# Self-attention of a decoder layer in eight half-query stages, with query operands and half of the constant rows drained by ScalarE

## The edit

Each group is worked in two stages, one for each half of the queries (512 of them), so there are eight stages of eight key tiles with four score chunks each. The jobs ahead of the first scores are those of one stage, 40 in place of 80; the side jobs of the seven other stages run beside the stage before. All in all there are as many max, bias and query jobs as before, and twice as many constant-row jobs of half the size. The constant rows of a stage must be in place before the stage begins: seven hand-overs in place of three.

Query operands are no longer drained by VectorE: ScalarE copies the bank to `q_wide` and GpSimd multiplies it by the mask into `q_blk`. Of the two constant-row jobs of a stage VectorE copies one and ScalarE the other; ScalarE does these copies in its own order, between exponentials. The side jobs' banks are therefore released by three semaphores. `probs` has four buffers of half the size, `v_ext` has two, and the products with values of a tile are made in one piece after the third chunk of the next tile.

```diff
-def near_range(J):
-    return max(0, P * J - KREL), min(S, P * J + P + KREL)
-def score_plan(J):
-    lo, hi = near_range(J)
+def near_range(J, c):
+    a, b = c * CHUNK, (c + 1) * CHUNK
+    lo, hi = max(a, P * J - KREL), min(b, P * J + P + KREL)
+    return (lo, hi) if lo < hi else (a, a)
...
+    biased = sorted({p[0] for p in plan if p[2] == "bias"})
+    slots = [[p for p in plan if p[0] in biased]] if biased else []
+    return slots + [[p for p in plan if p[0] == n] for n in range(NCH) if n not in biased]
...
+    cut = next(n for n in range(len(plan) + 1) if len({p[0] for slot in plan[:n] for p in slot}) >= len(SCORE_BANKS))
+    return slots[:cut] + pieces + slots[cut:]
...
+STAGES = 2 * NG
+TILES = STAGES * NT
 UNITS = G * NT
 SET = 4
-FIRST_JOBS = 5 * UNITS // 2
-BIAS_DONE = FIRST_JOBS - 2 * SET
-QUERY_JOBS = 2 * G
+HSET = NT // 2
+QUERY_AT = ((1, 1), (1, 3), (2, 1), (2, 3))
+FIRST_JOBS = 5 * UNITS // 4
+LEAD = 3
+QUERY_JOBS = G
 CHUNK = 512
-NCH = G * S // CHUNK
+NCH = G * CHUNK // 512
+NBUF = 4
...
-    for u in range(0, UNITS, SET):
+    for u in half_units(0):
...
-    for hg in range(1, NG):
-        for u in range(0, UNITS, SET):
-            plan += [("bias", hg, u + n, 0) for n in range(0, SET, 2)]
+    for s in range(1, STAGES):
+        for x, u in enumerate(half_units(s % 2)):
+            plan += [("bias", s, u + n, 0) for n in range(0, SET, 2)]
             for n in range(SET):
-                plan += [("max", hg, u + n, c) for c in range(2)]
-                if u + SET == UNITS:
-                    plan.append(("query", hg, n, 0))
-            if u == 0 and hg > 1:
-                plan += [("query", hg - 1, g, 1) for g in range(G)]
-        plan += [("rows", hg, w, 0) for w in range(2)]
-    plan += [("query", NG - 1, g, 1) for g in range(G)]
+                plan += [("max", s, u + n, c) for c in range(2)]
+                if (x, n) in QUERY_AT:
+                    plan.append(("query", s, QUERY_AT.index((x, n)), 0))
+        plan += [("rows", s, w, 0) for w in range(2)]
     return plan
...
+def by_scalar(job):
+    return job[0] == "query" or (job[0] == "rows" and job[2] == 1)
...
-        return kind != "query" or i > bias_end[(hg - 1) * NT + (7 if c else 4)]
+        return job[0] != "query" or i >= first_of[max(0, job[1] - 1) * NT]
...
-        probs = sbs("probs", [P, 2, NCH * CHUNK], F32)
+        probs = sbs("probs", [P, NBUF, NCH * 512], F32)
...
+            def spread_queries(s):
+                for g in range(G):
+                    n = s * G + g
+                    dst, src, mask = query_operands(q_wide[:, n % 2, :], g, s % 2)
+                    pool.wait_ge(wide_ready, n + 1)
+                    pool.tensor_tensor(dst, src, mask, ALU.mult).then_inc(wide_used, 1)
+                    pool.wait_ge(wide_used, n + 1)
+            spread_queries(0)
...
+            def side_copies(chunks):
+                for k, (kind, s, u, c) in enumerate(JOBS):
+                    if READY_CHUNKS[k] != chunks or not EMPTIED[k][0]:
+                        continue
+                    act.wait_ge(side_ready, k + 1)
+                    if kind == "query":
+                        n = s * G + u
+                        act.wait_ge(wide_used, n - 1)
+                        act.activation(q_wide[:, n % 2, :], side_bank(k), ACT.Copy).then_inc(wide_ready, 1)
+                    else:
+                        src, hg = side_bank(k).bitcast(BF16), s // 2
+                        for g in range(2):
+                            at = (hg * G + 2 * u + g) * S + s % 2 * CHUNK
+                            ins = act.activation(q_rows[0:CROWS, at:at + CHUNK], src[CPITCH * g:CPITCH * g + CROWS, 0:CHUNK], ACT.Copy)
+                        ins.then_inc(side_taken, 1)
+            def exps(s):
+                for T in range(s * NT, (s + 1) * NT):
                     for c in range(NCH):
-                        n = (hg * NT + J) * NCH + c
+                        n = T * NCH + c
+                        side_copies(n)
+                        if c == 0:
+                            act.wait_ge(probs_used, T + 1)
                         act.wait_ge(scores_ready, n + 1)
-                        act.activation(probs[:, J % 2, c * CHUNK:(c + 1) * CHUNK],
+                        act.activation(probs[:, T % NBUF, c * 512:(c + 1) * 512],
                                        ps[:, SCORE_BANKS[n % len(SCORE_BANKS)], :], ACT.Exp).then_inc(scores_used, 1)
...
-                    elif kind == "query":
-                        dst, src, mask = query_operands(src, u, c)
-                        dve.tensor_tensor(dst, src, mask, ALU.mult).then_inc(side_used, 1)
                     else:
-                        copy_rows(hg, u, src).then_inc(side_used, 1)
-                for done in range(NG - 1):
+                        copy_rows(s, src).then_inc(side_used, 1)
...
+            def const_rows(s):
+                c = s % 2
+                val, top = r_val[:, :, rows_of(c), :], units_of(key_max[:, :], c)
                 def part(n):
-                    return r_part[:, :, :, n * NH:(n + 1) * NH].rearrange("p i g j -> p g i j")
-                r(hg, 1, dve.tensor_tensor(key_max[:, :], half_max[:, :, 0], half_max[:, :, 1], ALU.max))
-                r(hg, 2, dve.scalar_tensor_tensor(key_max[:, :], key_max[:, :], -GUARD_ROOM, bias_max[:, :], ALU.add, ALU.add))
-                dve.wait_ge(far_step, (hg + 1) * FAR_STEPS)
-                r(hg, 3, dve.tensor_tensor(r_val[:, :, :, :], r_val[:, :, :, :], per_key(key_max[:, :]), ALU.subtract))
+                    return r_part[:, rows_of(c), :, n * NH:(n + 1) * NH].rearrange("p i g j -> p g i j")
+                r(s, 1, dve.tensor_tensor(top, units_of(half_max[:, :, 0], c), units_of(half_max[:, :, 1], c), ALU.max))
+                r(s, 2, dve.scalar_tensor_tensor(top, top, -GUARD_ROOM, units_of(bias_max[:, :], c), ALU.add, ALU.add))
+                dve.wait_ge(far_step, (s + 1) * FAR_STEPS)
+                r(s, 3, dve.tensor_tensor(val, val, per_key(key_max[:, :], c), ALU.subtract))
                 for n in range(NPART):
-                    r(hg, 4 + 2 * n, dve.tensor_copy(part(n), r_val[:, :, :, :]))
+                    r(s, 4 + 2 * n, dve.tensor_copy(part(n), val))
                     if n < NPART - 1:
-                        r(hg, 5 + 2 * n, dve.tensor_tensor(r_val[:, :, :, :], r_val[:, :, :, :], part(n), ALU.subtract))
-            def copy_rows(hg, w, src):
+                        r(s, 5 + 2 * n, dve.tensor_tensor(val, val, part(n), ALU.subtract))
...
+            def copy_o(s):
+                hg, c = s // 2, s % 2
+                dve.wait_ge(probs_used, (s + 1) * NT + NBUF)
+                dve.tensor_copy(o_grp[:, hg, c * CHUNK:(c + 1) * CHUNK], ps[:, OB + c, :]).then_inc(o_copied, 1)
...
+            def rows_job(out, c, w):
+                for i in range(HSET):
+                    mm = pe.transpose(out.bitcast(BF16)[:, i * P:(i + 1) * P],
+                                      r_part[:, c * HSET + i, w * 2:w * 2 + 2, :].rearrange("p g s -> p (g s)"), identb[:, :])
                 return mm
...
+                        taken, count = EMPTIED[k - len(SIDE)]
+                        other = wide_ready if JOBS[k - len(SIDE)][0] == "query" else side_taken
+                        pe.wait_ge(other if taken else side_used, count)
...
+                    if s == 0 and at == 0 and stage > 0 and J == 0:
+                        k = job_place("rows", stage)
+                        pe.wait_ge(side_used, EMPTIED[k - 2][1])
+                        pe.wait_ge(side_taken, EMPTIED[k - 1][1])
                     if first and number >= len(SCORE_BANKS):
                         pe.wait_ge(scores_used, number - len(SCORE_BANKS) + 1)
                     if kind == "bias":
+                        if J == first_near(stage % 2):
+                            pe.wait_ge(wide_used, (stage + 1) * QUERY_JOBS)
```

More of the change, by code:

```diff
@@ L100, in score_plan @@
                 n = min(b - i, 512 - pos % 512)
-                plan.append((pos // S, pos % S // 512, pos % 512, "far", g, i, n))
+                plan.append((pos // 512, pos % 512, "far", g, i, n))
                 i += n
                 pos += n
-    halves = [range(max(0, P * J + w * HALF - KREL), min(S, P * J + (w + 1) * HALF + KREL), B16) for w in range(2)]
+    halves = [range(max(lo, P * J + w * HALF - KREL), min(hi, P * J + (w + 1) * HALF + KREL), B16) for w in range(2)]
     for pair in zip_longest(*halves):
@@ L109, in score_plan, with far_column, value_plan @@
                 pos = (i - lo) * G
-                plan.append((pos // S, pos % S // 512, pos % 512, "bias", w, i, 1))
+                plan.append((pos // 512, pos % 512, "bias", w, i, 1))
     return plan
[L114 to L130, removed]
+def far_column(J, c, g, i):
+    lo, hi = near_range(J, c)
+    width = CHUNK - (hi - lo)
+    i = i - c * CHUNK
+    return (hi - lo) * G + g * width + (i if i < lo - c * CHUNK else i - (hi - lo))
```

(135 more changed lines are left out.)

130 lines of the change are left out of this document (71 added, 59 removed).

## The computation

```python
# x: (1, 1024, 128); H = 16, D = 8, K = 64
qkv = q @ in_proj_weight.T + in_proj_bias
qh, kh, vh = ...                      # (b, h, l, d) each
qh = qh / math.sqrt(d)
scores = jnp.einsum('bhid,bhjd->bhij', qh, kh)
rel = jnp.clip(pos[None, :] - pos[:, None], -K, K) + K
bias_r = jnp.einsum('bhid,rd->bhir', qh, rel_pe)
bias = jnp.take_along_axis(bias_r, jnp.broadcast_to(rel[None, None], (b, h, l, l)), axis=-1)
attn = jax.nn.softmax(scores + bias, axis=-1)
out = jnp.einsum('bhij,bhjd->bhid', attn, vh)
x = _layernorm(x + (out @ out_w.T + out_b))
x = _layernorm(x + xattn(ctx_768, x, mask))
x = _layernorm(x + ffn(x))
```

## Where the time went without the edit

| what | before |
| --- | --- |
| median of 3 runs | 538.98 us (538.74 to 540.71) |
| profiled execution | 539.23 us, span 537.5 us |
| TensorE matmul busy | 434.9 us (81%) |
| VectorE busy | 365.9 us (68%) |
| ScalarE busy | 239.4 us (45%) |
| GpSimd busy | 79.2 us (15%) |
| TensorE on the chain that ended last | 68% of the span |
| VectorE on that chain | 18% |

### Profiler output for the unedited kernel

The page is one execution under the profiler, slowest core; times in us unless marked ns, Lnnn a source line. Parts: engine busy times, 40 slices in busy tenths (PEclk is TensorE's granted clock), DMA queues, the critical chain, the costliest instruction groups (busy, mean ns, idle before and its releaser), DMA issues.

```text
span 537.5 us, 10580 instructions
## 1 busy us (share of the span) xinstructions
PE 434.9 (81%) x4240; PEld 228.7 (43%) x4240; DVE 365.9 (68%) x718; ACT 239.4 (45%) x422; POOL 79.2 (15%) x79
## 2 busy tenths in 40 slices
PE   5446737999999999899996899966899999974361
PEld 3211205555545555455553576554433344322131
DVE  2759995888878888688897421025455766649795
ACT  2301104445545554455543556611487666630342
POOL 2323240000200002000020000002403324411001
PEclk9568766999999999999998899976799999985565
DMA  5697800000000000000000000000000000000001
GB/s 127 170 192 182 205 12 1 1 2 3 1 2 1 2 2 1 1 3 1 3 1 1 2 2 2 2 1 0 0 9 0 9 11 11 8 7 0 1 0 40
DMA packets 10985, 13.74 MB, mean 26 GB/s; under 512 B 4892, under 2 KB 8573, under 8 KB 10365
## 3 DMA queue, kind: packets, MB, share of 16 engines
q1 hardware_dynamic: 10941, 13.11, 10.4%
HBM read 10.91 MB, written 2.20 MB: 24 GB/s over the span
## 4 chain that ended last, share of the span: by engine, by line
PE 68%; DVE 18%; issue 6%; ACT 3%; POOL 2%; DMA 1%; POOLq 0%; SPq 0%; DVEq 0%; ACTq 0%
PE ps L1611 12%; PE ps L1470 11%; PE ps L1575 10%; PE ps L1583 7%; PE ps L1699 7%; PE ps L1709 5%; DVE half_max L1085 3%; PE ps L1580 3%; ACT probs L861 2%; DVE q_rows L1146 2%; PE ps L1476 1%; PE ps L1482 1%; DVE x_den_rec L1357 1%; DVE half_max L1109 1%; PE ps L1437 1%
## 5 line engine op out<-in xcount | busy, mean ns | idle before, releaser
L861 ACT ACTIVATE probs<-ps 128x512 f32<-128x512 f32 x256 | 137.8, 596 | 128.3 <-PE ps L1583 69.9
L1109 DVE TENSOR_REDUCE half_max<-ps 128x1 f32<-128x512 f32 x192 | 120.6, 683 | 22.2 <-PE ps L1470 22.0
L1470 PE MATMUL ps<-k_rows,q_rows 120*128 120x512 bf16 x256 | 90.6, 417 | 9.7 <-DVE half_max L1085 9.3
L1611 PE MATMUL ps<-probs,v_ext 128*32 128x512 f32 (+4 forms) x960 | 71.1, 402 | 1.2 <-ACT probs L861 1.2
L1583 PE MATMUL ps<-q_rows,k_rows 120*128 120x256 bf16 (+6 forms) x368 | 66.4, 283 | 0.0
L1303 DVE TENSOR_TENSOR p_sum<-p_sum,xp 128x2048 f32<-128x2048 f32 x19 | 44.1, 2321 | 15.9 <-ACT xp L909 15.9
L1575 PE MATMUL ps<-q_blk,pe_win 128*64 128x64 f32 x1472 | 54.2, 229 | 0.0
L1575 PEld LDWEIGHTS ps<-q_blk,pe_win 128*64 128x64 f32 x1472 | 49.7, 142 | 4.6 <-issue 1.8
L1470 PEld LDWEIGHTS ps<-k_rows,q_rows 120*128 120x128 bf16 x256 | 22.2, 101 | 50.2 <-DVE half_max L1085 19.0
L1583 PEld LDWEIGHTS ps<-q_rows,k_rows 120*128 120x128 bf16 x368 | 30.9, 99 | 25.6 <-ACT probs L861 8.8
L909 ACT ACTIVATE xp<-ps,tile_bias,rn_ctx 128x512 f32<-128x512 f32 x48 | 33.4, 777 | 14.6 <-PE ps L1699 11.1
(11 more groups left out here) (193 smaller groups left out, 505.9 us busy)
## 6 DMA issues: line engine op xcount, KB each, us to landing
k_rows<-k_parts_d SPq DMA_DIRECT2D x12, 216.2 KB
q_rows<-q_parts_d SPq DMA_DIRECT2D x4, 576.0 KB
k_rows<-in_onehot_dram SPq DMA_DIRECT2D x4, 432.4 KB
k_parts_d<-k_part SPq DMA_DIRECT2D x3, 288.2 KB, 3.2
cx<-in_ctx_dram SPq DMA_DIRECT2D x18, 48.0 KB, 1.8
q_parts_d<-q_part SPq DMA_DIRECT2D x3, 256.0 KB, 3.0
w_ffn<-in_w_ffn_dram SPq DMA_DIRECT2D x1, 768.0 KB, 4.9
xT<-in_xT_dram SPq DMA_DIRECT2D x1, 512.0 KB
```

What stands on the lines that cost most here:

```text
L861: act.activation(probs[:, J % 2, c * CHUNK:(c + 1) * CHUNK], ps[:, SCORE_BANKS[n % len(SCORE_BANKS)], :], ACT.Exp).then_inc(scores_used, 1)
L1109: dve.tensor_reduce(half_max[:, u, c:c + 1], src, AX.X, ALU.max).then_inc(side_used, 1)
L1470: return pe.matmul(out, qr(hg, u // NT, u % NT * P, P), kr(hg, u // NT, c * 512, 512), start=True, stop=True)
L1611: mm = pe.matmul(out, v_ext[:, J, g, :], rhs, start=(J == 0 and all(p[1] // 512 != bank for p in pieces[:x])), stop=True, skip_group_check ...
```

## Forecast, written ahead of the run

VectorE was to set the time up to about 83 us, then TensorE to 346 us. 539 - 26 (earlier start) + 13.5 (moved work) + 3 (hand-overs) - 6 (idle time back) gave about 523 us, range 511 to 536.

## Timing with the edit

The edit saved 2.7% of the run time.

The changed kernel takes 525.48 us (median of 4 runs, 524.37 to 525.59) against 539.85 us for the kernel before in the same job: a ratio of 0.973, 95% interval 0.9703 to 0.9757. That is 14.4 us less.

A forecast was written before the change was run, and what follows sets the result against it.

The forecast's parts named there:

- The earlier start: Ahead of the scores: 19.4 us of paired maxima, about 4.5 of bias jobs, 2 of constant rows leave; scores 26 us earlier.
- The moved work: Beside the scores, on TensorE: 32 more max jobs cost 11 us, eight bias and four query jobs about 2.5 us.
- Hand-overs and idle time: Seven hand-overs replacing three: 3 us more in all; of TensorE's 9.5 us idle in 207 us, 6 us come back.
- VectorE can follow: In the attention: VectorE gives up 15.8 us of query operands and some 5 of row copies, takes 22 us of maxima.
- strongest way to slower: ScalarE's late copies between exponentials hold score and side banks: 4 us lost at each of seven hand-overs, about 554 us; slower 0.09.

## Looking back

### Why the prediction was right, and what it rested on without knowing

The prediction was 523 us, range 511 to 536, and the kernel takes 525.48 us. Its sum, taken apart:

- **The earlier start.** It said that 16 paired maxima (each a VectorE reduction of two banks at once), 8 bias jobs and halved constant rows ahead of the first score bring the scores forward by 26 us. The first score matmul moved from 86.18 to 60.28 us, 25.9 us. The total hides two errors against each other. For the maxima and bias jobs it said 24 us, from the mean durations of 1.214 and 0.417 us; VectorE was through with them 21.75 us earlier (53.91 in place of 75.66 us), since neighbouring instructions overlap: 28 paired maxima keep VectorE busy for 32.3 us, 1.15 us each. For the constant rows and copies it said 2 us, and they took 4.15 us less (10.52 to 6.37 us), 1.4 of them because one small VectorE maximum took 1.61 us beside a GpSimd addition before and 0.17 us after. That such a gain reaches the end was shown apart: the kernel before with half of its first jobs left out had its rows 20.2 us earlier and ran 18.8 us faster (521.99 against 540.81 us).
- **The moved work.** It priced 32 maxima at 0.34 us of TensorE and the other jobs at 2.5 us, 13.5 us in all. TensorE's busy time in the attention rose by 15.1 us (255.0 to 270.0). Leaving 32 max and 8 bias jobs out of the changed kernel gave 510.60 us, 14.9 us less, with 13.1 us less TensorE time. In the attention that was 11.2 us of TensorE's busy time and 4.8 us of its idle time. The price was right in kind and a little low.
- **Hand-overs and idle time.** It allowed 3 us for four more hand-overs from one stage to the next and expected 6 us of idle time back, 3 us net. TensorE's idle time fell from 16.0 to 12.0 us, 4 us net, but not where this was expected: beside the side jobs, where the 6 us were to come back, it went from 9.5 to 10.1 us, and in the last stretch, which became half as long, from 6.6 to 1.9 us. That the net came out is luck.
- **What was not in the sum:** 1.2 us in the part behind the attention, no more than its scatter between the kernels.

So the attention was to grow by 10.5 us and grew by 10.8 us, from the first score matmul to the last copy of its output.

The weakest step is the one on VectorE, which said that VectorE can follow. In the changed kernel it could, but the working behind it was wrong and the relief of VectorE, the query operands and half of the row copies drained by ScalarE, got no price. The prediction let VectorE give up 15.8 us of query operands and 5 us of row copies against 22 us of maxima, about 1 us more in all. VectorE's busy time in the attention rose by 17.3 us (186.5 to 203.8). The row copies gave only 2.9 us (9.6 to 6.7), eight bias jobs of 4.8 us were left out, and so were the small instructions that make the constant rows, now seven sets of half the size in place of three, 6.3 us more (11.3 to 17.6).

And the relief has a large price. With the eight half-query stages kept and VectorE draining everything again the kernel took 551.88 us, 26.4 us more than the changed kernel and 11 us more than the one before. With only the query operands back on VectorE it took 544.54 us (4.8 us of that in the last stage, where TensorE waits 2.9 us for a VectorE reduction of another block), with only the row copies 529.21 us. I had put the kernel without relief at 525.5 to 530 us before that run, and this failed outright. The prediction called VectorE nearly full and yet let TensorE alone set the time; that holds only while VectorE has room.

VectorE's busy share does not show this: it is 78% with the relief (193.2 of 249 us) and 78% without it (213.6 of 275 us), and in the kernel before it was even 82% (171.2 of 208 us). What shows it is the length of the stages, which grew by 26 us for 20.4 us of VectorE's work, and the hand-over. All maxima of a stage must be drained before its constant rows can be made, and those must be in place before its first score. With VectorE late, TensorE runs out of scores while VectorE's constant rows, the transposes and the copies still take 5.1 us, at every one of seven hand-overs. TensorE was idle for 26.2 us in these seven chains without the relief and for 7.8 us with it; over all of the seven stages its idle time was 27.6 us in place of 10.1. Its granted clock over them was 0.93 in place of 0.98. In the six microseconds behind each hand-over it was 0.50 to 0.55 at three of the seven and 0.72 to 0.73 at the other four, against 0.72 at one and 1.00 at six in the changed kernel. The same matmuls took 8.5 us longer. 17.5 + 8.5 = 26 us.

The main cause of the measured 14.4 us is therefore one mechanism and one condition. Half of the work ahead of the first score was put beside the scores: 25.9 us earlier, against 10.8 us of growth. The condition is that ScalarE and GpSimd take about 20 us of drains off VectorE; without it the growth is larger than the whole gain (551.88 us). The relief alone is not the cause: in the four whole groups it gave 543.29 us, against 540.81 us before, though there GpSimd also stretched VectorE's instructions at the hand-overs, by 2.4 us at each of three. No run put back the four half-size `probs` buffers or the products with values made in one piece, so what these are worth by themselves is not shown; the shorter idle time of the last stretch may come from them.

The prediction's strongest way to slower was also aimed at the wrong engine. It feared ScalarE's new copies between exponentials. Giving ScalarE's row copies back to VectorE made the kernel 3.7 us slower, so they cost less on ScalarE than they had on VectorE. The danger was VectorE.

The Trainium skill, page "Perfetto Trace Analysis", section "Optimizing Scalar/DVE Operations", says that offloading from a saturated VectorE to ScalarE or even GpSimd may make sense. In the eight stages the runs agree, with 26.4 us. In the four whole groups, where VectorE was busy for 82% of the time before it, the same offload gained nothing (543.29 against 540.81 us), so the busy share did not tell where it pays.

### What to carry to other kernels

Work that stands ahead of the main loop is worth moving under it if the loop's limiting engine pays less for it than the start gains: here 10.8 us against 25.9. Add the moved work to every engine that drains it, small instructions included, and look at what must be finished by the next hand-over, not at a busy share. When a change is a split and an offload together, price both: each alone made this kernel slower (551.88 and 543.29 us against 540.81), and together they took off 14 us.

### What the runs showed of the hardware

- VectorE and GpSimd got in each other's way. With four GpSimd multiplies of 128x512 running (5.75 us for the four), VectorE's subtraction on `r_val` took 1.66 us in place of 0.69, its cast to bf16 1.39 us in place of 0.43, and a tiny 128x32 maximum 0.69 us in place of 0.19. The Trainium skill, page "SBUF — State Buffer", section "SBUF: two separate sides", describes the port pair that the two engines share as an exclusive lock held for a whole instruction; the stretched instructions and the plain ones that follow agree with it. In the changed kernel the same subtractions on half the data keep to a mean of 0.426 us, since GpSimd is through with the queries by then.
- TensorE's clock stays low for longer than the hole that comes before it. In the kernel without the relief TensorE had 0.7 us of matmuls in 4.7 us (131.7 to 136.4 us), and the granted clock was 0.50, 1.2 GHz, from 136 to 142 us. In the changed kernel 2.0 us of idle time at the hand-over near 130 us were followed by 0.50 and 0.69 in the next two windows of 2 us, while the clock stayed at 1.00 through the hand-over at 200 us, which left TensorE idle for 1.25 us.
